# Expert results scattered to token rows by GpSimd, instead of stored by slot and gathered at the end

**Profiler page.** One profiled execution on the slowest core, in us unless ns is written; L12 is line 12 of the kernel. 1 busy time (PEld: TensorE's weight loads), 2 busy tenths in 40 slices (PEclk: granted clock), 3 DMA queues, 4 the chain that ended last, 5 costly groups with the idle time before them and its releaser, 6 DMA issues.

```text
span 2914.6 us, 69430 instructions; the slowest of 8 cores (2853.4 to 2914.6 us)
## 1 busy us (share of the span) xinstructions
PE 2525.4 (87%) x24086; PEld 1525.9 (52%) x24118; DVE 1429.3 (49%) x2616; ACT 1777.5 (61%) x2686; POOL 422.9 (15%) x521
## 2 busy tenths in 40 slices
PE   3577798999999999999999999888889898898881
PEld 1343344444434334333333332378888798888881
DVE  4456565755446544344433321355554565555655
ACT  2355545887767787776888889644444454454541
POOL 1111111111011000002100010022113121231213
PEclk9798899999999999999999999989999999999995
DMA  7566744556444446334433359409797897988959
GB/s 166 117 174 173 207 157 153 170 161 227 124 145 150 152 140 202 116 104 132 118 99 105 99 119 196 113 30 168 132 179 127 141 173 130 181 134 143 181 133 314
DMA packets 251261, 436.06 MB, mean 150 GB/s; under 512 B 26150, under 2 KB 147110, under 8 KB 250928
## 3 DMA queue, kind: packets, MB, share of 16 engines
q0 software_dynamic: 149648, 200.84, 36.3%
q1 hardware_dynamic: 101280, 230.79, 26.7%
HBM read 449.82 MB, written 116.39 MB: 194 GB/s over the span
## 4 chain that ended last, share of the span: by engine, by line
PE 68%; DMA 13%; issue 6%; ACT 6%; DVE 5%; SPq 1%; another core or an unknown queue 1%; POOL 1%; DVEq 0%; ACTq 0%; POOLq 0%
PE pAV L977 16%; PE pS L956 11%; PE PJ L919 8%; PE pS L1051 8%; PE PJ L927 8%; DMA w_sb<-w 6%; PE pS L1065 4%; PE pAV L1051 4%; ACT probs L1148 3%; PE pAV L1065 3%; DMA xs<-xt 2%; PE PJ L987 2%; PE PJ L1030 2%; PE PJ L1075 1%; DVE st L1225 1%
## 5 line engine op out<-in xcount | busy, mean ns | idle before, releaser
L1148 ACT ACTIVATE probs<-pS 128x1024 bf16<-128x1024 f32 (+3 forms) x1280 | 1071.8, 906 | 302.4 <-PE pS L956 294.1
L977 PE MATMUL pAV<-probs,vr 128*128 128x512 bf16 (+3 forms) x2560 | 675.2, 351 | 12.7 <-DVE probs L1281 10.5
L956 PE MATMUL pS<-qT,kr 64*128 64x512 bf16 (+3 forms) x2560 | 455.7, 353 | 19.2 <-ACT probs L1148 17.3
L1051 PE MATMUL pS<-xT,w_sb 128*128 128x0 bf16 x5632 | 363.9, 221 | 33.6 <-issue 23.3
L956 PEld LDWEIGHTS pS<-qT,kr 64*128 64x128 bf16 x2560 | 132.7, 93 | 486.3 <-issue 474.6
L1245 DVE TENSOR_TENSOR tt<-PJ,tab 128x1024 bf16<-128x1024 f32 x160 | 194.9, 1219 | 335.0 <-PE PJ L919 324.0
L1051 PEld LDWEIGHTS pS<-xT,w_sb 128*128 128x128 bf16 x5632 | 329.2, 98 | 42.4 <-issue 39.0
L1179 ACT ACTIVATE su<-pS 128x512 bf16<-128x512 f32 x330 | 197.0, 597 | 179.5 <-PE pS L1051 162.3
L919 PE MATMUL PJ<-xnT,wk_sb 128*128 128x512 bf16 x1024 | 255.7, 396 | 55.2 <-DVE xto L1263 30.3
L977 PEld LDWEIGHTS pAV<-probs,vr 128*128 128x128 bf16 x2560 | 172.3, 98 | 243.0 <-issue 190.2
L1464 DVE TENSOR_TENSOR hT<-su,pS 128x512 bf16<-128x512 bf16 x330 | 226.6, 687 | 146.4 <-ACT su L1179 141.7
(11 more groups left out here) (153 smaller groups left out, 2398.7 us busy)
## 6 DMA issues: line engine op xcount, KB each, us to landing
w_sb<-w POOLq DMA_DIRECT2D x64, 1024.0 KB, 27.6
vr<-v_scr SPq DMA_DIRECT2D x160, 384.0 KB, 4.6
kr<-k_scr SPq DMA_DIRECT2D x160, 256.0 KB, 3.7
xs<-xt SPq DMA_DIRECT2D x64, 512.0 KB, 5.0
w_sb<-w POOLq DMA_DIRECT2D x16, 2048.0 KB, 50.7
y_scr<-ysb SPq DMA_DIRECT2D x128, 256.0 KB, 7.4
v_scr<-vext POOLq DMA_DIRECT2D x64, 384.0 KB, 3.8
k_scr<-kab POOLq DMA_DIRECT2D x64, 256.0 KB, 3.1
```

What stands on the lines that cost most here:

```text
L956: m = pe.matmul(pS[n % 2][:, hh, off:512], kr[c % NKV][hs, ks], qt[hs, pr % 2, off:512])
L977: m = pe.matmul(pAV[:, hh, off:512], vr[c % NKV][:, s % 8, 64 * hh:64 * hh + 128], probs[n % 4][:, hh, off:512], start=False, stop=(s == 1 ...
L1051: m = pe.matmul(pUV[slot][:, x, :].shape_from_register(sr[gg]), w[:, kc, 128 * fc:128 * (fc + 1)], xT[:, kc, 512 * gg:512 * (gg + 1)].shap ...
L1148: a_.activation(probs[n % 4][:, :, off:512], pS[n % 2][:, :, off:512], AF.Exp, scale=SCALE).then_inc(S["a_e"], 1)
```

**Old kernel.**

| what | value |
|---|---|
| time, median of 3 runs | 2918.3 us (2908.22 to 2987.12) |
| profiled execution | 2916.1 us, span of the slowest core 2914.6 us |
| TensorE busy in 2100 to 2400 us | 267.80 of 300 us |
| share of the DMA engines, 2100 to 2800 us | GpSimd's queue q0 80.7%, SyncE's queue q1 10.6% |
| y_scr<-ysb in 2100 to 2800 us | 93 issues of 256 KB, median 7.5 us to landing |
| w_sb<-w | 1 MB: median 27.6 us to landing; 2 MB: 50.7 us |
| busy share of the DMA engines, 2842 to 2915 us | 0.95 |
| last work of TensorE | ends at about 2852 us |

**Task.**

```python
x = x + attention(layernorm(x))
h = layernorm(x)
vals, idx = top_k(h @ Wg, 2)                # two experts a token
weights = scatter(softmax(vals), idx)
for e in range(8):
    u, v = h @ W1[e], h @ W2[e]
    y = (u * sigmoid(u) * v) @ W3[e]
    out += y * weights[..., e]
x = x + out
```

**Patch.** The two rows of y_scr that belong to a token now lie next to each other, at 2 * token and 2 * token + 1 of its group. YT is issued by GpSimd as a scatter by the same indices that the gathers into xrow use; an index over the bound of 1023 is dropped, which is the case for empty slots. For this, xg holds each token's row twice (written by one broadcast store) and the indices count in steps of 256 for a block of 128 tokens. CG becomes one plain load of 512 KB a block, issued by SyncE, in place of two gathers by GpSimd; the loads 12 to 15 are placed ahead of the sums 4 to 11 in the program.

```diff
@@ program
-    for j in range(8, 12):
+    for j in range(8, 16):
         yield ("CG", j)
     for j in range(4, 12):
         yield ("CB", j)
         yield ("CS", j)
         if j == 4:
             yield ("CX", 15)
-    for j in range(12, 16):
-        yield ("CG", j)
...
-    xg = [nc.dram_tensor(f"xg{h}", [512, DM], BF16).ap() for h in range(4)]
-    y_scr = [nc.dram_tensor(f"y_scr{h}", [NSLOT, DM], BF16).ap() for h in range(4)]
+    xg = [nc.dram_tensor(f"xg{h}", [1024, DM], BF16).ap() for h in range(4)]
+    y_scr = [nc.dram_tensor(f"y_scr{h}", [1024, DM], BF16).ap() for h in range(4)]
...
@@ SyncE
-                elif k == "YT":
-                    p, kb, b, kk = ev[1:]
-                    q = 8 * p + kb
-                    sp.wait_ge(S[f"pj{b}"], kk + 1)
-                    row = 512 * (p // 2) + 128 * (kb % 4)
-                    sp.dma_start(out=y_scr[2 * (p % 2) + kb // 4][row:row + 128, :], in_=ysb[q % 4][:, :]
-                                 ).then_inc(S[f"st_y{q % 4}"], 16)
+                elif k == "CG":
+                    j = ev[1]
+                    r = ya_at(j)[0]
...
+                    sp.dma_start(out=yab[r][:, :, :], in_=y_scr[j // 4][256 * (j % 4):256 * (j % 4 + 1), :].rearrange(
+                        "(p r) c -> p r c", r=2)).then_inc(S[f"ld_ya{r}"], 16)
@@ GpSimd
-                g_.reg_mov(bound, 511)
+                g_.reg_mov(bound, 1023)
...
-                        g_.dma_start(out=xg[j // 4][128 * (j % 4):128 * (j % 4 + 1), :], in_=xn2[x][:, :]
+                        g_.dma_start(out=xg[j // 4][256 * (j % 4):256 * (j % 4 + 1), :].rearrange("(p r) c -> p r c", r=2),
+                                     in_=xn2[x][:, :].unsqueeze(1).broadcast_to([128, 2, DM])
                                      ).then_inc(S["st_xg1" if x else "st_xg"], 16)
...
-                    elif k == "CG":
...
-                        g_.indirect_dma_start(
-                            ya[r][:, :], None, y_scr[j // 4][:, :],
-                            bass.IndirectOffsetOnAxis(gis[:, j, 0:1], 0)).then_inc(S[f"ld_ya{r}"], 16)
-                        g_.indirect_dma_start(
-                            yb[r][:, :], None, y_scr[j // 4][:, :],
-                            bass.IndirectOffsetOnAxis(gis[:, j, 1:2], 0)).then_inc(S[f"ld_yb{r}"], 16)
+                    elif k == "YT":
+                        p, kb, b, kk = ev[1:]
+                        g, q = 2 * (p % 2) + kb // 4, 8 * p + kb
+                        g_.wait_ge(S[f"pj{b}"], kk + 1)
                         g_.indirect_dma_start(
+                            y_scr[g][:, :], bass.IndirectOffsetOnAxis(idx[g][:, p // 2, kb % 4:kb % 4 + 1], 0),
+                            ysb[q % 4][:, :], None,
+                            bounds_check=bound, oob_is_err=False).then_inc(S[f"st_y{q % 4}"], 16)
```

More of the change, by code:

```diff
@@ L468, in build_nc @@
     iotai = inp("iotai", [128, 128], BF16)
-    tokvi = inp("tokvi", [128, 1])
+    tokvi = inp("tokvi", [128, 2])
     yo = nc.dram_tensor("yo", [OWN, DM], F32, kind="ExternalOutput").ap()
@@ L556, in build_nc @@
     iota = at("iota", HI, 97632, [128, 128], BF16)
-    tokv = at("tokv", HI, 97888, [128, 1], F32)
+    tokv = at("tokv", HI, 97888, [128, 2], F32)
     nb = [at(f"nb{r}", HI, 97984 + 32 * r, [128, 2], F32) for r in range(2)]
@@ L570, in build_nc @@
            for r in range(3, 15)]
[L571 to L574, removed]
+    yab = [at(f"yab{r}", HI, 61440 + 4096 * r, [128, 2, DM], BF16) for r in range(4)]
+    yab += [at(f"yab{r}", LO, 4096 * (r - 4), [128, 2, DM], BF16) for r in range(4, 12)]
     with ExitStack() as top:
@@ L578, in build_nc @@
         S = {}
-        for name in SEMS.split() + [f"ld_xc{j}" for j in range(15)] + [f"ld_y{c}{j}" for c in "ab" for j in range(12)]:
+        for name in SEMS.split() + [f"ld_xc{j}" for j in range(15)] + [f"ld_ya{j}" for j in range(12)]:
             S[name] = en(nc.semaphore(name))
@@ L680, in _ @@
                         "p (a c) -> p a c", a=2)).then_inc(S[f"ld_xo{b}"], 16)
-                elif k == "YT":
-                    p, kb, b, kk = ev[1:]
-                    q = 8 * p + kb
-                    sp.wait_ge(S[f"pj{b}"], kk + 1)
-                    row = 512 * (p // 2) + 128 * (kb % 4)
-                    sp.dma_start(out=y_scr[2 * (p % 2) + kb // 4][row:row + 128, :], in_=ysb[q % 4][:, :]
-                                 ).then_inc(S[f"st_y{q % 4}"], 16)
+                elif k == "CG":
+                    j = ev[1]
+                    r = ya_at(j)[0]
+                    if j == 0 or j == 8 or j == 12:
+                        for x in range(4):
+                            sp.wait_ge(S[f"st_y{x}"], 16 * {0: 30, 8: 31, 12: 32}[j])
+                    if j == 0:
+                        sp.wait_ge(S["p_xt"], 128)
+                    if j == 4:
+                        sp.wait_ge(S["p_uv"], 512)
+                    if j >= 12:
+                        sp.wait_ge(S["d_cb"], 2 * (j - 11))
+                    sp.dma_start(out=yab[r][:, :, :], in_=y_scr[j // 4][256 * (j % 4):256 * (j % 4 + 1), :].rearrange(
+                        "(p r) c -> p r c", r=2)).then_inc(S[f"ld_ya{r}"], 16)
                 elif k == "CX":
@@ L839, in _ @@
                                          ).then_inc(S[f"ld_v{x}"], 16)
-                    elif k == "CG":
[L841 to L851, removed]
-                        g_.indirect_dma_start(
-                            ya[r][:, :], None, y_scr[j // 4][:, :],
-                            bass.IndirectOffsetOnAxis(gis[:, j, 0:1], 0)).then_inc(S[f"ld_ya{r}"], 16)
-                        g_.indirect_dma_start(
-                            yb[r][:, :], None, y_scr[j // 4][:, :],
-                            bass.IndirectOffsetOnAxis(gis[:, j, 1:2], 0)).then_inc(S[f"ld_yb{r}"], 16)
+                    elif k == "YT":
+                        p, kb, b, kk = ev[1:]
+                        g, q = 2 * (p % 2) + kb // 4, 8 * p + kb
+                        g_.wait_ge(S[f"pj{b}"], kk + 1)
+                        g_.indirect_dma_start(
+                            y_scr[g][:, :], bass.IndirectOffsetOnAxis(idx[g][:, p // 2, kb % 4:kb % 4 + 1], 0),
+                            ysb[q % 4][:, :], None,
+                            bounds_check=bound, oob_is_err=False).then_inc(S[f"st_y{q % 4}"], 16)
         @blk.tensor
@@ L1431, in _ @@
                                         ).then_inc(S["d_hp"], 1)
-                        v.tensor_scalar(mm[:, x, 0:32], iota[:, 0:32], pqf[:, 1, x:x + 1], tokv[:, 0:1],
+                        v.tensor_scalar(mm[:, x, 0:32], iota[:, 0:32], pqf[:, 1, x:x + 1], tokv[:, x % 2:x % 2 + 1],
                                         ALU.is_equal, ALU.mult).then_inc(S["d_hp"], 1)
@@ L1440, in _ @@
                     v.tensor_scalar(em, PJ[b][:, 0:32], 0.0, float(NOROW), ALU.is_equal, ALU.mult).then_inc(S["d_it"], 1)
-                    v.tensor_scalar(ixf, PJ[b][:, 32:64], 128.0, -1.0, ALU.mult, ALU.add).then_inc(S["d_it"], 1)
+                    v.tensor_scalar(ixf, PJ[b][:, 32:64], 256.0, -1.0, ALU.mult, ALU.add).then_inc(S["d_it"], 1)
                     v.wait_ge(S["d_it"], 3 * i + 2)
@@ L1483, in _ @@
                         v.wait_ge(S["d_wp"], 8)
-                    v.scalar_tensor_tensor(xc[rx][:, :], ya[r][:, :], wp[:, j, 0:1], xc[rx][:, :],
+                    v.scalar_tensor_tensor(xc[rx][:, :], yab[r][:, 0, :], wp[:, j, 0:1], xc[rx][:, :],
                                            ALU.mult, ALU.add).then_inc(S["d_cb"], 1)
-                    v.wait_ge(S[f"ld_yb{r}"], 16 * held)
                     v.wait_ge(S["d_cb"], 2 * j + 1)
-                    v.scalar_tensor_tensor(xc[rx][:, :], yb[r][:, :], wp[:, j, 1:2], xc[rx][:, :],
+                    v.scalar_tensor_tensor(xc[rx][:, :], yab[r][:, 1, :], wp[:, j, 1:2], xc[rx][:, :],
                                            ALU.mult, ALU.add).then_inc(S["d_cb"], 1)
@@ L1506, in host_tables @@
     iota = np.ascontiguousarray(np.broadcast_to(np.arange(128), (128, 128))).astype(ml_dtypes.bfloat16)
-    tokv = (p[:, None] + 1).astype(np.float32)
+    tokv = (2 * p[:, None] + 1 + np.arange(2)[None, :]).astype(np.float32)
     return tabk, page, tri, bdm, np.ascontiguousarray(rv), np.ascontiguousarray(base), iota, tokv
```

**Effect.** The kernel now needs 2.8% more time.

The changed kernel takes 2999.45 us (median) against 2918.3 us: the ratio is 1.0279, with a 95% interval of 1.0237 to 1.032, so it is slower. The medians are those of all five runs; runs in which the cores of a die had a lower clock (among them 3139.29 and 3247.33 us of the changed kernel) are left out of every ratio. The profiled execution took 2988.25 us, its slowest core, core 6, 2986.7 us; the same core took 2909.9 us before.

A forecast was written before the change was run, and what follows sets the result against it. The prediction took TensorE as close to bound in the expert stage, the weight stream only just keeping up. Terms: 2918 + 119 (seven times 17) - 15 at the end = 3022, rounded to 3020 us, range 2950 to 3070.

The forecast's parts named there:

- TensorE's waits for weights: Expert stage: TensorE's 43.0 us of waits for weights, about 6 us at each of seven changes of expert, disappear.
- The fifth copy of a half: Change of expert: VectorE's fifth copy into ysb waits for the first store behind the weights, holding back hT 22 us.
- TensorE runs 4 us ahead: Change of expert: TensorE is about 4 us ahead of VectorE, taken off the 22 us delay.
- The half before: Half before the delayed one: loads of 27.6 us against some 18 us between buffer reuse, about 5 us more.
- The end gains 15 us: End of the kernel: last gather waited 30.11 us for stuck stores, DMA engines 95% busy, so 15 us gained.
- The strongest case for the other side: Expert stage and end: scatters overtake weights, 24 MB unwritten, the 43 us mostly go, end gains 15 us: about 2870 us.

**Why the prediction was right.**

The change was forecast to make the kernel slower, 3020 us with a range of 2950 to 3070; it takes 2999.45 us against 2918.3 us. The forecast was the sum 2918 + 7 * 17 - 15: 17 us lost at each of seven changes of expert, 15 us gained at the end. The main cause is the one that was forecast: the result stores now share GpSimd's queue with the next expert's weights, land later (one followed through the trace 35.04 us after its issue, where the stores before landed after a median of 7.5 us), and with four staging buffers VectorE's fifth copy of a half has to wait for the first of them. On the slowest core VectorE waits 117.8 us for this, once at each of the seven changes of expert, and TensorE 120.3 us for VectorE's product hT, where it waited 3.8 us before. Two runs show that it is the cause. With eight buffers in place of four the wait is gone, and the changed kernel takes 2871.24 us against 2898.62 us of the kernel before, timed together with it. With nothing changed in the old kernel but the queue of its plain stores, it goes from 2898.62 to 3026.2 us, and the same wait appears, 146.0 us.

Point by point:

- *TensorE's waits for weights, 43.0 us, about 6 us at each change, would go.* They went to zero. But 43.0 us was core 0, the slowest before; core 6, the slowest after the change, had only 15.4 us of them to lose. Core 0 grew by 35.9 us, core 6 by 76.8 us. The sum was worked out on the one core where the change had most to give.
- *The fifth copy of a half comes 22 us late.* 16.8 us on average on core 6 (117.8 / 7), at most 19.2. The estimate took the landing of the last weights, a load of 2 MB, from core 0: 50.7 us after its issue, less 5 us because three quarters of the store traffic go. On core 6 these loads took a median of 44.1 us before (2100 to 2800 us) and 37.7 us after, so there the gain was near the 5 us allowed and the start was lower; on core 0 they went from 49.9 to 34.5 us, a larger gain than was allowed for.
- *TensorE runs 4 us ahead, which hides part of it.* It hid nothing: 120.3 us of waiting against VectorE's 117.8. In the change of expert that was followed TensorE stopped 1.5 us after the time at which the copy should have come and went on 1.4 us after the copy, so the delay came through whole.
- *The half before, in which the weights are issued, loses 5 us more.* On core 6 it lost nothing. In the cycle followed, its first two copies (2231.08 and 2235.62 us) come ahead of the first weight issue (2238.08); their scatters, at 2232.55 and 2237.09, do too, and the next two, at 2241.33 and 2245.55, have only the first two loads of 1 MB ahead of them. These are the four that have to land before the other copies of that half.
- *The end gains 15 us, since the last gathers no longer wait for stores held up behind other issues.* It gained 7.3 us on core 6 and 9.8 us on core 0 (75.4 to 65.6 us from the last UV matmul to the end). That the stores left SyncE's queue is one part of it: with them put back there, and the plain loads kept, core 6 takes 75.6 us for this stretch, all of the gain lost. It is not all of it: with the stores alone moved to GpSimd in the kernel before, and its gathers kept, core 0 takes 74.9 us, and the median of the eight cores is 74.4 us against 73.7 before and 67.0 after the change.
- *The strongest case for the other side: scatters that overtake the weights, about 2870 us, a gain of 48 us.* They don't overtake: the scatter that was followed landed 40.1 us after the issue of the last load ahead of it, and such loads took 37.7 us. But a kernel that need not wait for them comes out faster than before as well: with eight buffers the gain is 27.4 us (2871.24 against 2898.62).

So the mechanism and the sign were right. That the time came within 21 us is partly luck, since terms with errors of both signs cancel: for a change of expert 22 - 4 - 6 + 5 = 17 us was forecast, and on core 6 it was 16.8 - 0 - 2.2 (15.4 / 7) + 0 = 14.6 us, 102 us for seven where 119 were forecast; from the first to the last UV matmul the time grew by 91.9 us, and of the rest 9.8 us are small gaps of TensorE without a shown cause, which shrank from 53.6 to 43.8 us.

What the 24 MB of unwritten slots may be worth shows in the kernel with eight buffers: no wait for weights remains, where the changed kernel with its stores put back on SyncE's queue, all slots written, has 17.7 us on core 6, and from the first to the last UV matmul core 6 takes 929.8 us against 962.3 (median of the eight cores: 928.5 against 943.6). That it is the missing bytes, and not their change of queue, was not tested by itself; with all slots written from GpSimd's queue, in the kernel before, no wait for weights is left either, but there TensorE has 146.3 us of waiting for hT.

The Trainium skill's page "DMA: Bandwidth & Descriptors", section "Queues, rings and completion order", says that a DMA engine goes round-robin between the queue rows it has work for. It says there, of the queues of SyncE and ScalarE, that an engine consumes the descriptors of a ring in their order, though a later one may finish its write before an earlier one. By the first rule a store on SyncE's queue need not wait for the weights on GpSimd's; that one on GpSimd's must is the second rule carried over to that queue, which is a reading of ours. The traces agree with both, with medians of 7.5 us and 19.9 us for the same plain stores on core 0.

**What to carry to other kernels.**

Here small transfers (gathers, scatters and plain stores) took on the waiting time of the queue that they were put on. Before moving one, look at what a small transfer already on that queue needs to land, and count whether the buffers behind it cover that time. If they don't, add buffers before judging the move: here four more buffers of 2 KB a partition turned a loss of 2.8% into a gain of 1.0%, each against the kernel before as timed with it. And work out the sum on several cores: here core 0 set the time of the profiled execution before and core 6 after.

**What the runs showed of the hardware that was not expected.**

- After a stall TensorE ran slower for a while. In the 19 us in which it stood on core 6 the granted clock fell, 0.63 on average, and from 2324.5 to 2330.3 us, with TensorE at work again, it was 0.50, the level of 1.2 GHz; then it was 0.98. The first 16 matmuls after the stall took 1.84 us, where 16 of the same kind took 1.02 us ahead of it, and the next 32 took 3.51 us, where 32 had taken 1.90 us. Over the whole stage this doesn't add up to a loss against before: TensorE is busy for 862.28 us from the first to the last UV matmul, and was for 862.36 us.
- Before the change the last Y3 of core 6 was strung out while the final loads began: single matmuls with gaps that the profile calls issue, from 2836.2 to about 2861 us, where core 0 took from 2841.2 to about 2848 us. From 2780 us on these gaps of Y3 come to 13.1 to 23.1 us on cores 4 to 7, and there are none on cores 0 to 3; with the change at most 0.2 us is left on a core. Why these four cores, and what the gaps are, stays open.
